# A two-stage expert kernel: the first two experts of stage one in plain fp32, relu kept in SBUF, the weights' low halves on GpSimd

**Profile.** How to read it: one execution, slowest core, us unless ns; L and a number is a source line. 1 busy time by engine, 2 the same in 40 slices (tenths; PEclk the granted TensorE clock), 3 DMA queues, 4 the chain that set the end, 5 groups by cost and what they waited for, 6 DMA issues and landing times. The chain is left out here.

```text
span 90.7 us, 1695 instructions; the slowest of 8 cores (88.7 to 90.7 us)
## 1 busy us (share of the span) xinstructions
PE 78.5 (87%) x579; PEld 73.3 (81%) x579; DVE 70.7 (78%) x161; ACT 49.5 (55%) x124; POOL 39.8 (44%) x43
## 2 busy tenths in 40 slices
PE   4999385579969949989988996999999999999980
PEld 4998274479959839979867995889999999999960
DVE  1433689999999999999997795574499999993950
ACT  2221294706975855987940421462497749799200
POOL 1060379899977690044686613000000001776440
PEclk9999999995899999999999999999999999999999
DMA  1989999970000960000000000000000194000001
GB/s 26 253 163 219 323 345 284 336 281 23 0 0 4 217 246 0 4 0 7 0 0 0 0 0 0 0 7 0 0 0 3 21 282 172 0 0 0 0 4 58
DMA packets 2632, 7.42 MB, mean 82 GB/s; under 512 B 432, under 2 KB 832, under 8 KB 2624
## 3 DMA queue, kind: packets, MB, share of 16 engines
q1 hardware_dynamic: 2336, 7.23, 27.2%
q10 hardware_dynamic: 288, 0.09, 0.4%
HBM read 7.18 MB, written 0.15 MB: 81 GB/s over the span
## 5 line engine op out<-in xcount | busy, mean ns | idle before, releaser
L483 ACT ACTIVATE hF<-up_ps,pcol 128x256 f32<-128x256 f32 x64 | 26.3, 476 | 12.4 <-PE up_ps L293 12.4
L819 POOL TENSOR_TENSOR facc<-facc,gated 128x256 f32<-128x256 f32 x12 | 12.8, 1064 | 30.9 <-DVE gated L694 30.1
L660 DVE TENSOR_TENSOR hlo<-hF,hhi 128x512 fp32r<-128x512 f32 x30 | 23.9, 797 | 1.6
L346 PE MATMUL down_ps<-hlo,w2hi 128*128 128x256 f32 x64 | 18.9, 296 | 2.9 <-DVE hlo L660 2.4
L287 PE MATMUL up_ps<-zhi,w1lo 128*128 128x256 f32 x64 | 18.7, 294 | 1.5 <-DVE zhi L630 1.5
L340 PE MATMUL down_ps<-hhi,w2lo 128*128 128x256 f32 x64 | 18.3, 287 | 0.4 <-DVE gated L694 0.3
L293 PE MATMUL up_ps<-zlo,w1hi 128*128 128x256 f32 x64 | 18.5, 295 | 0.0
L288 PE MATMUL up_ps<-zhi,w1hi 128*128 128x256 f32 x64 | 18.5, 290 | 0.0
L341 PE MATMUL down_ps<-hhi,w2hi 128*128 128x256 f32 x64 | 17.8, 280 | 0.0
L346 PEld LDWEIGHTS down_ps<-hlo,w2hi 128*128 128x128 f32 x64 | 12.0, 188 | 4.7 <-DVE hlo L660 3.8
L225 PE MATMUL up_ps<-zeros 128*128 128x256 f32 x73 | 14.1, 337 | 1.2 <-DVE zeros L750 1.2
(11 more groups left out here) (128 smaller groups left out, 103.1 us busy)
## 6 DMA issues: line engine op xcount, KB each, us to landing
wraw<-experts SPq DMA_DIRECT2D x8, 512.0 KB, 11.5
gbc<-gate_rows SPq DMA_DIRECT2D x4, 512.0 KB, 5.4
shp<-decay_shapes SPq DMA_DIRECT2D x1, 384.0 KB, 13.9
wattn<-attn_weights SPq DMA_DIRECT2D x1, 260.0 KB, 3.5
xs<-x_rows SPq DMA_DIRECT2D x1, 128.0 KB, 2.8
out_rows<-xs SPq DMA_DIRECT2D x1, 128.0 KB, 1.7
ident_t<-identity ACTq DMA_DIRECT2D x1, 64.0 KB, 3.0
gate_rows<-gT SPq DMA_DIRECT2D x2, 8.0 KB
```

The source lines that it names most:

```text
L346: return pe.matmul(dst, w2hi[:, e, tile(d)], hlo[:, G % NH, i * SEQ:(i + 1) * SEQ], start=False, stop=(d == DQ - 1))
L483: act.activation(hF[:, G % NH, i * SEQ:(i + 1) * SEQ], up_ps[G % NU][:, i * SEQ:(i + 1) * SEQ], ACT.Relu, bias=pcol[:, COL_B1 + n:COL_B1 + ...
L660: dve.tensor_tensor(hlo[:, G % NH, :], hF[:, G % NH, :], hhi[:, G % NH, :].bitcast(F32), ALU.subtract).then_inc(lo_done, 1)
L819: pool.tensor_tensor(facc[:, :], facc[:, :], gated[:, e % 2, :], ALU.add).then_inc(sum_done, 1)
```

**Starting point.**

| what | value |
|---|---|
| time, median of 3 runs | 92.03 us (91.95 to 92.42) |
| time of the profiled execution | 92.51 us |
| its span (slowest core, the one shown) | 90.7 us |
| spans of all cores | 88.7 to 90.7 us, granted clock 0.981 to 1.000 |
| PE / DVE / ACT / POOL busy | 78.5 / 70.7 / 49.5 / 39.8 us |
| relu on ScalarE (L483) | 64 times, 26.3 us in all |
| cast of an activation on ScalarE (L492) | 621 ns each |
| low half of an activation on VectorE (L660) | 30 times, mean 797 ns |
| low half of a weight matrix on GpSimd (L806, L808) | 14 times, 20.0 us in all |
| gating on VectorE, out of PSUM (L694) | 14 times, mean 475 ns |
| granted clock, 20 to 24 us | 0.57 |
| granted clock in the other stretches | 1.00 |

**Reference program.**

```python
def _L0_attn_ref(x, decay_logit, out_scale, q_scale, k_scale):
    ...
    scores = jnp.einsum('btv,bsv->bts', x * q_scale, x * k_scale)
    weights = decay ** jnp.maximum(diff.astype(jnp.float32) - 1.0, 0.0) * causal
    retrieved = jnp.einsum('bts,bsv->btv', scores * weights, x)
    return retrieved * out_scale

def _L0_ffn_ref(x, Wq, bq, Wk, bk, Wv, bv, Wo, bo, Wg, bg, W1, b1, W2, b2):
    B, S, H, D, E = (4, 128, 128, 512, 8)
    ...
    attn = jax.nn.softmax(scores, axis=-1)
    a = jnp.einsum('bqk,bkh->bqh', attn, v) @ Wo + bo
    x = x + a
    gates = jax.nn.softmax(x @ Wg + bg, axis=-1)
    hmid = jax.nn.relu(jnp.einsum('bsh,ehd->bsed', x, W1) + b1)
    eout = jnp.einsum('bsed,edh->bseh', hmid, W2) + b2
    y = jnp.einsum('bse,bseh->bsh', gates, eout)
    return x + y

x = x + 0.5 * _L0_ffn_ref(_layernorm(x), ...)
x = x + _L0_attn_ref(_layernorm(x), ...)
x = x + 0.5 * _L0_ffn_ref(_layernorm(x), ...)
```

**Change tried.** In stage one, the pairs of experts 0 and 1 (p = 0 to 3) and the last down product of both stages take their operands whole: one fp32 matmul on the raw weights and unsplit activations, which TensorE executes as two instructions. No high or low weights of experts 0 and 1 are needed before stage two: there a DMA that casts writes the high halves. Weight casts on VectorE go away and ScalarE does those of experts 2 to 7, between its relus; all low halves of weights go to GpSimd, and its sums over experts to VectorE, with the gated products in PSUM. The load of expert 7 and of the decay shapes is issued after the gates' rows, and the zero fills of the first attention are cut. More high halves of activations go to ScalarE.

```diff
...
-FILL = {"xT": 6, "u": 4, "uT": 14, "q": 2, "probs": 8, "context": 2, "up": 4, "retrieval": 2}
+FILL = {"xT": 0, "uT": 14, "q": 2, "probs": 8, "context": 2, "up": 4, "retrieval": 2}
...
-GATES_T_AT = 5
-GATES_EVAC_AT = 4
-GATE_AT = (9, 10, 11, 12, 13, 14)
-HI_ON_ACT = (9, 10, 12, 13, 14)
+GATES_T_AT = (3, 4)
+GATES_EVAC_AT = (2, 2)
+GATE_AT = (8, 9, 10, 11, 12, 14)
 GATE_HALVES = 2
 
-
...
+WHOLE, IN_BANK, IN_SBUF = range(3)
+WHOLE_UP = 4
+MODE = ((WHOLE,) * WHOLE_UP + (IN_SBUF,) * (NPAIR - 1 - WHOLE_UP) + (WHOLE,),
+        (IN_SBUF,) * (NPAIR - 1) + (WHOLE,))
+HI_ON_DVE = ((4, 5, 6), (1, 4, 7, 10))
+SPLITS = [(k, p) for k in range(PHASES) for p in range(NPAIR) if MODE[k][p] != WHOLE]
+HIS_ACT = [(k, p) for k, p in SPLITS if p not in HI_ON_DVE[k]]
+HIS_DVE = [(k, p) for k, p in SPLITS if p in HI_ON_DVE[k]]
+KEPT = [(k, p) for k in range(PHASES) for p in range(NPAIR) if MODE[k][p] != IN_BANK]
+NF = 6
+
+W_HALF = PAIR * P
+CASTS_FIRST = ((2, 0), (2, 1))
+CASTS_AT = {0: ((3, 0),), 1: ((3, 1),), 2: ((4, 0), (4, 1)), 3: ((5, 0),), 4: ((5, 1),),
+            5: ((6, 0),), 6: ((6, 1),), 9: ((7, 0),), 10: ((7, 1),)}
+DMA_CASTS = (0, 1)
+LOADS_FIRST = 7
+DPOW_AT = 11
...
+        gated = [b[:, SEQ:2 * SEQ] for b in down_ps]
...
+            for e in range(LOADS_FIRST):
                 sp.dma_start(wraw[:, e, :, :], experts[:, e, :, :]).then_inc(w_in[e], 16)
-            sp.dma_start(shp[:, :, :, :], decay_shapes).then_inc(shapes_in, 16)
...
+                if k == 0:
+                    for e in range(LOADS_FIRST, NE):
+                        sp.dma_start(wraw[:, e, :, :], experts[:, e, :, :]).then_inc(w_in[e], 16)
+                    sp.dma_start(shp[:, :, :, :], decay_shapes).then_inc(shapes_in, 16)
...
-                fill(FILL["up"])
+                if k:
+                    fill(FILL["up"])
...
+            def up_whole(k, p):
+
+                e = p // PPE
+                if p % PPE == 0:
+                    pe.wait_ge(w_in[e], 16)
+                free = bank_free(k, p)
+                if free:
+                    pe.wait_ge(*free)
+                for tokens in (tile(0), tile(1)) if p == 0 else (slice(0, SEQ),):
+                    if p == 0:
+                        pe.wait_ge(z_done, TL * k + 1 + tokens.start // P)
+                    for i in range(PAIR):
+                        d = (p % PPE) * PAIR + i
+                        dst = pair_bank(k, p)[:, i * SEQ + tokens.start:i * SEQ + tokens.stop]
+                        last = pe.matmul(dst, wraw[:, e, 0, tile(d)], zF[:, tokens], start=True, stop=True)
+                last.then_inc(up_ready, 1)
...
+                if k == 0 and p < WHOLE_UP:
+                    up_whole(k, p)
+                    return
...
+                if MODE[k][p] == WHOLE:
+                    pe.wait_ge(relu_done, PAIR * (NPAIR * k + p + 1))
+                    for i in range(PAIR):
+                        d = (p % PPE) * PAIR + i
+                        last = pe.matmul(dst, wraw[:, e, 1, tile(d)], kept(k, p)[:, i * SEQ:(i + 1) * SEQ],
+                                         start=(d == 0), stop=(d == DQ - 1))
+                else:
+                    if p % PPE == 0:
+                        if k == 0:
+                            pe.wait_ge(w2hi_done[e], 1)
+                        if k == 0 or e in DMA_CASTS:
+                            pe.wait_ge(w2lo_done[e], 1)
                     pe.wait_ge(*hi_of(k, p))
...
+                    for i in range(PAIR):
+                        d = (p % PPE) * PAIR + i
+                        cols = slice(i * SEQ, (i + 1) * SEQ)
+                        pe.matmul(dst, w2lo[:, e, tile(d)], hhi[:, slot(k, p), cols], start=(d == 0), stop=False)
+                        pe.matmul(dst, w2hi[:, e, tile(d)], hhi[:, slot(k, p), cols], start=False, stop=False)
                         if i == 0:
-                            pe.wait_ge(lo_done, (NPAIR - 1) * k + p + 1)
-                        last = low(dst, e, p, i, G)
...
+                            pe.wait_ge(*lo_of(k, p))
+                        last = pe.matmul(dst, w2hi[:, e, tile(d)], hlo[:, slot(k, p), cols], start=False, stop=(d == DQ - 1))
                 last.then_inc(down_ready, 1)
...
-            fill(FILL["u"])
...
-                pe.wait_ge(zhi_done, TL * (k + 1))
-                for p in range(PPE):
-                    up_high(k, p, 0)
-                logits(k)
-                pe.wait_ge(zlo_done, k + 1)
+                if k:
+                    pe.wait_ge(zhi_done, 1 + TL)
+                    for p in range(PPE):
+                        up_high(k, p, 0)
+                    logits(k)
+                    pe.wait_ge(zlo_done, k + 1)
                 for p in range(NPAIR + LAG):
                     if p < NPAIR:
                         up(k, p)
-                    if p == GATES_T_AT:
+                    if k == 0 and p == 0:
+                        logits(k)
+                    if p == GATES_T_AT[k]:
...
+            def cast_w_hi(e, n):
                 act.wait_ge(w_in[e], 16)
...
+                cols = slice(0, W_HALF if (e, n) == (NE - 1, 1) else HID)
+                act.copy(whi[:, e, n, cols], wraw[:, e, n, cols]).then_inc((w1hi_done, w2hi_done)[n][e], 1)
...
+                    for e, n in CASTS_FIRST:
+                        cast_w_hi(e, n)
...
+                        for e, n in CASTS_AT.get(p, ()):
+                            cast_w_hi(e, n)
+                    if k == 0 and p == DPOW_AT:
+                        act.wait_ge(shapes_in, 16)
+                        act.wait_ge(log_decay_done, 1)
+                        act.activation(dpow[:, :, :], shp[:, 1, :, :], ACT.Exp, scale=log_decay).then_inc(dpow_done, 1)
...
-                    split_w1_hi(0)
...
-                if k == 0:
-                    split_w2_hi(0)
...
-                if k == 0:
-                    split_w1_hi(2)
-                    split_w2_hi(2)
-                    split_w1_hi(3)
-
                 for i in range(TL):
                     dve.wait_ge(a_ready, TL * k + i + 1)
                     if i == 0:
                         dve.wait_ge(ub_done, k + 1)
-                    dve.tensor_tensor(zhi[:, tile(i)], context_ps[i], ub[:, tile(i)], ALU.add).then_inc(zhi_done, 1)
-                for i in range(TL):
-                    dve.tensor_tensor(facc[:, tile(i)], context_ps[i], ub[:, tile(i)], ALU.add).then_inc(z_done, 1)
-                dve.wait_ge(z_done, TL * (k + 1))
-                dve.tensor_tensor(zlo[:, :], facc[:, :], zhi[:, :].bitcast(F32), ALU.subtract).then_inc(zlo_done, 1)
+                    if k == 0:
+                        dve.tensor_tensor(zF[:, tile(i)], context_ps[i], ub[:, tile(i)], ALU.add).then_inc(z_done, 1)
+                    else:
+                        dve.tensor_tensor(zhi[:, tile(i)], context_ps[i], ub[:, tile(i)], ALU.add).then_inc(zhi_done, 1)
+                if k:
+                    for i in range(TL):
+                        dve.tensor_tensor(zF[:, tile(i)], context_ps[i], ub[:, tile(i)], ALU.add).then_inc(z_done, 1)
+                    dve.wait_ge(z_done, TL * (k + 1))
+                    dve.tensor_tensor(zlo[:, :], zF[:, :], zhi[:, :].bitcast(F32), ALU.subtract).then_inc(zlo_done, 1)
+
+            def split_z():
+                dve.wait_ge(z_done, TL)
+                dve.tensor_copy(zhi[:, :], zF[:, :]).then_inc(zhi_done, 1)
+                dve.wait_ge(zhi_done, 1)
+                dve.tensor_tensor(zlo[:, :], zF[:, :], zhi[:, :].bitcast(F32), ALU.subtract).then_inc(zlo_done, 1)
+
+            def residual():
+                dve.wait_ge(x2T_done, 1)
+                dve.tensor_tensor(facc[:, :], zF[:, :], x2T[:, :], ALU.add).then_inc(facc_set, 1)
...
+            def add(k, e):
+
+                dve.wait_ge(gate_done, (NE - 1) * k + e + 1)
+                if k == 0 and e == 0:
+                    dve.wait_ge(facc_set, 1)
+                if e >= 1:
+                    dve.wait_ge(sum_done, (NE - 2) * k + e)
+                if e < NE - 2:
+                    so_far = zF if k and e == 0 else facc
+                    dve.tensor_tensor(facc[:, :], gated[e % 4], so_far[:, :], ALU.add).then_inc(sum_done, 1)
+                else:
+
+                    for t in (1, 0):
+                        dve.tensor_tensor(facc[:, tile(t)], gated[e % 4][:, tile(t)], facc[:, tile(t)], ALU.add
+                                          ).then_inc(end_sum_done, 1)
...
+                if k == 0:
+                    split_z()
+                    residual()
                 for p in range(NPAIR):
-                    if p not in HI_ON_ACT and p < NPAIR - 1:
-                        hi(k, p)
                     if p == 0:
                         gate_sum(k)
+                    if (k, p) in HIS_DVE:
+                        hi(k, p)
+                    if (k, p) in SPLITS:
+                        lo(k, p)
                     for e in range(NE - 2):
                         if p == GATE_AT[e]:
```

(153 more changed lines are left out.)

92 lines of the change are left out of this document (7 added, 85 removed).

**After the run.** New time over old: 0.955, so faster.

The changed kernel takes 88.09 us (median of 4 runs, 87.84 to 88.42) against 92.22 us (91.95 to 92.65): a ratio of 0.955, 95% interval 0.949 to 0.961. It is faster by 4.1 us, about half of the 7.9 us that were forecast, and lies just above the forecast range. The profiled execution took 87.84 us, its span (slowest core) 85.8 us; the cores' spans are 83.4 to 85.8 us with a granted clock of 0.98 to 1.00.
The page of the changed kernel: the span, busy times, and two groups (total and mean ns of one ahead of the idle time before).

What follows compares the result with a forecast made beforehand. Stage one was taken to be set by VectorE or ScalarE, no longer by weights. Savings of 4.5 + 2.7 + 0.7, about 7.9 us, less a little for expert 7's late load, gave 84.3 us, between 82.0 and 87.8.

Steps and rivals of the forecast that it cites:

- The earlier start of stage one: First attention: without VectorE's weight casts and load wait, and with GpSimd's subtractions after it, stage one begins about 4.5 us sooner.
- the length of stage one: Stage one, 31 us before, shortens by 2 to 4 us to some 28, set by VectorE or ScalarE; 2.7 in the sum.
- VectorE's work, 27 to 29 us: Stage one: eleven low halves at about 1.25 us, three casts, gating and sums take VectorE 27 to 29 us.
- ScalarE's sum of 26 us: Stage one: 13 us of relus, 8 casts of activations and 12 of weights at 0.62, 26 us in all.
- The end of stage two: Stage two: the unsplit last pair takes away most of a tail of two subtractions, about 0.7 us.
- The rival: Stage one: removed fills keep the clock at 0.57 throughout, TensorE's 24.5 us become 43, kernel about 98 us; slower had chance 0.04.

**Why the prediction was only half right.**

**The main cause of the gain** is that VectorE, which holds stage one in both kernels, no longer splits the operands of the first four pairs. The kernel became 4.1 us faster (0.955 of the time before, 0.949 to 0.961). From its first split of an activation (a cast for the high half, a subtraction for the low half) to the end of stage one VectorE has at most 1.0 us of gaps on any core, before and after. That stretch shrank from 27.7 to 21.4 us in the mean of the cores; as it begins 1.2 us later, the stage ends 5.1 us sooner. The plain pairs need neither high and low weights of the first two experts, nor a split z, nor splits of their activations. With these pairs split again, and the casts that they need back in the first attention, the stretch took 28.4 us and the kernel 1.016 of the time before. Those casts alone, put back with the pairs still plain, left the stretch at 21.0 us and cost about 0.5 us (0.961 of the time before). So some 5 us of the difference ((1.016 - 0.961) x 92.4 us) belong to the plain pairs, a lower granted clock at the start of that run's stage one included.

**The earlier start of stage one** was forecast at 4.5 us and was 5.0 us: right in size, in part by luck. The first attention became 4.2 us shorter in the mean of the cores (10.9 to 6.7 us from the first transpose to the first up product); another 0.8 us is an earlier first transpose, for which the forecast had nothing. In the kernel before, TensorE was still at zero fills and what stood behind them when that transpose's operand was ready (5.7 us on the slowest core, transposed at 7.3). The reason given, casts of weights on VectorE and the wait for their load, accounts for about 2.5 of the 4.2 us: with four casts put back the attention took 9.2 us. That the rest is GpSimd's quiet and the unsplit z fits the traces, but no run shows it by itself. And the start was worth less than its length: with those casts stage one began 2.4 us later and the kernel was only some 0.5 us slower, as TensorE waits up to 2.7 us for the gates in the changed kernel anyway.

**The step that failed is the length of stage one.** The forecast added up VectorE's work, 27 to 29 us, took it for the length of the stage, about 28 us, and had it 2.7 us shorter. The work was right: on the slowest core VectorE is busy 27.3 us there, where it was 30.6. (It counted eight casts given up, where the timelines have seven, and passed over two low halves of weights, 1.9 us, that also left VectorE; its sum, made of what stays, does not hang on either. ScalarE's sum of 26 us was 24.0.) The length was not: 31.0 us before, 31.0 after. An engine's total gives the length of a stage only if the engine is fed from the stage's start. Four pairs that need no split leave VectorE 5.4 us of work in the first 10.6 us of the stage on the slowest core; its first split of an activation begins at 23.3 us, 10.6 us into the stage, where it was 3.3 us into it, and the remaining 21.9 us of work fill 22.3 us. In the kernel before it was busy 30.6 of 31.7 us.

**What makes the rest so long is GpSimd.** Its sixteen subtractions for the low halves of weights, 22.4 us, now lie inside stage one. Beside them a low half of an activation takes 1.16 us in the mean, and with twelve of them left out 0.69; a cast 1.15 and 0.43. With those twelve left out the kernel took 85.26 us against 92.77, 0.919 of the time before. By these ratios quieting GpSimd buys back 3.6% of 92.2 us, about 3.3 of the 3.8 us by which the forecast missed; by the end of stage one, 43.8 to 41.1 us in the mean of the cores, it is 2.7 us. TensorE did not wait for the low halves of weights in the changed kernel, so it is VectorE's speed and not their lateness that cost this. The forecast knew the price of one such low half (1.64 us) and put it into the sum of the work, but not behind an idle stretch.

That fits what the Trainium skill says on its page "SBUF — State Buffer", section "Who interferes with whom": a VectorE instruction with two inputs in SBUF contends with a GpSimd instruction that reads SBUF, and one with at most one SBUF input outside the two-port modes does not. Here the trace agrees: gating, which takes one of its two wide inputs out of PSUM, takes 475 ns before, 480 after and 485 with GpSimd mostly quiet, while the low half with two SBUF inputs, 0.69 us with GpSimd mostly quiet, takes up to 1.89 us beside it. The cast has one SBUF input and slowed as well, so by that rule it would have run in a two-port mode, which no run here shows.

**TensorE's wait for the gates** was not foreseen. The gates stood on VectorE behind the two instructions that split z and the residual, which took 1.4 to 1.5 us each beside GpSimd (0.28 to 0.42 us when GpSimd was held back), and their transposes in TensorE's queue ahead of the fifth pair: 2.6 us of waiting on the slowest core, 0.4 to 2.7 us on the others. With the transposes behind the sixth pair and expert 7 loaded early the kernel took 0.942 of the time before (0.938 to 0.945), 1.2 us less. Moving the transposes alone gained nothing (0.959), as expert 7's load hangs on the gates' rows and ScalarE then waited 1.2 to 3.7 us for it. Holding GpSimd back until the gates are done brought them 1.7 us sooner in the mean but gained nothing either (0.967): its subtractions met VectorE later, where the eleven low halves then took 14.8 to 15.6 us against 12.0 to 12.8.

**The end of stage two** was forecast to lose 0.7 us; all that follows stage one lost 0.2 us. Little more was to be had: in the kernel before TensorE waited only 0.3 us for the two subtractions of that tail (slowest core).

**The rival** was a low clock through stage one for want of fills, put at 98 us (its own terms, 84.3 + 43 - 28, make 99). It did not come: on the slowest core the granted clock was 1.00 in all of stage one. Two other cores show 0.98 in the mean of the span, both 0.72 from 18 to 24 us, and neither is the slowest. The low clock of the kernel before does not explain the gain either: three cores had 0.79 from 18 to 26 us there and five had 1.00, and stage one took 31.0 to 31.1 us on all eight.

What stays open is how the two losses, GpSimd's subtractions and the wait for the gates, add up: no run had both a quiet GpSimd and the gates' transposes moved. With GpSimd mostly quiet VectorE waits 2.1 to 3.0 us for ScalarE's casts, so ScalarE's queue looks like the next to hold the stage, which was not tested by itself.

**What to carry to other kernels.**

When work is taken off the front of a stage, ask when the engine that holds the stage gets its first piece of work: its total counts only from there on. Moving a stream of subtractions from an attention into the next stage does not make them free, if they slow the engine that the next stage waits for; look for a place where they meet instructions that they did not slow, as the gating here, or none at all. And before a wait is moved, see what hangs on its far side: here a load was chained to it.

**What the runs showed of the hardware that was not expected.**

Putting GpSimd's subtractions off did not make them cost VectorE less: with a later start the eleven low halves of stage one took 14.8 to 15.6 us on the eight cores, where they had taken 12.0 to 12.8. Nor is the price of one instruction fixed: beside six subtractions in a row, from 20.86 to 29.68 us, the same cast of 128x512 took 0.43 us and, two microseconds later, 1.50 us. What decides between the two no run shows.
